# Expert block of a gated cross-attention layer: unsplit down-projections, a POOL that only issues transfers, 16-bit rank products, weight rows in 2 KB pieces

## The chip, the cores and the metric

The kernel runs on all eight NeuronCores of one Trainium2 chip. Each core takes one batch element (512 tokens of 512 channels), and the cores exchange nothing. The metric is the device time of the slowest core in microseconds. Engines are named as in the profile: PE (TensorE), DVE (VectorE), ACT (ScalarE), POOL (GpSimd) and SP (SyncE).

## The reference

For each of 8 batch elements, x and ctx are 512x512 float32:

1. Cross-attention: layer norm of x, 16 heads of 32 from x to ctx, output projection with bias; the result times tanh(g_xattn) is added to x.
2. A second block on the layer norm of the new x: causal attention with RMS norm, a latent of 64 for keys and values, rotary parts, 16 heads; output projection, residual.
3. A mixture of experts on the RMS-normed rows y:

```
logits = y @ Wgate + bias;  the two largest of 8, softmax over the two
shared  = (silu(y @ sWg) * (y @ sWu)) @ sWd          # inner width 256
routed  = sum over the 2 chosen experts e:  p_e * (silu(y @ Wg[e]) * (y @ Wu[e])) @ Wd[e]
```

The sum of 2 and 3, times tanh(g_ffn), is added to x. Nearly everything in the change lies in part 3.

## The kernel before

Each engine's program is written out by hand in one block and ordered by semaphores; there is no planner. What an engine does next is the next instruction of its own list, so a wait holds up all that stands behind it.

**Split products.** A float32 product is done as three products of a format that TensorE multiplies faster (fp32r). Each operand is stored twice: `main`, a rounded copy that ACT writes, and `rest`, the operand less `main`, which DVE or POOL writes. `TERMS` lists the pairs main x main, rest x main, main x rest, and `split_sum` (the function around L53) runs them over the 128-row chunks. A product in plain float32 appears in the profile as two records.

**The shared expert and the routing.** After the second attention, PE turns the rows y (L1634), multiplies them by gate and up weights of the shared expert (`wide`), computes the logits and turns them (L1737). DVE picks the two experts of each token (from L1165). `ranks` (L1668 to L1673) counts on PE how many tokens before each one chose the same expert: one product with a strictly triangular 0/1 matrix and ten with an all-one matrix, all float32, 22 records. DVE turns the ranks into places in 15 slots of 128 rows (up to L1224); `rows_and_shares` (L1681) gives each slot its row numbers and shares, and DVE stores them (L1232, L1234). The hidden rows of the shared expert are split into `hT` (ACT `hidden_main`, L849; POOL `hidden_rest`, L566), and `down(t)` multiplies them by the split down weights into four banks. L1137 adds y to the base rows `x_tok`; L1277 and L1283 add the shared expert.

**The slots.** An expert is served in slots: the first eight slots belong to the eight experts, the other seven are for experts with more than 128 tokens, and `starts` holds, in registers read by `value_load`, where their weights lie. ORDER = (4, 0, 1, 2, 3, 5, 6, 7) is the order of the first eight. For slot i:

- POOL gathers 128 rows from DRAM (`gather`, L549, an indirect transfer). Buffers alternate, so `gather(i)` waits until PE has turned slot i - 2 (`s_turned`).
- PE turns them (`turn_rows`, L1690), ACT copies (L822), DVE writes the rest (L1252).
- ACT writes the main part of gate and up weights in two halves (L806), DVE the rest in two (L1247); ACT (L815) and POOL (L541, `rest_of_down`) do the same for the down weights.
- PE multiplies in two parts of six records each (`gate_up`, L1702); ACT applies silu (L829), DVE multiplies (L1259), PE turns the result (L1715), ACT and DVE split it (L836, L1263).
- `s_down` is six records at the helper's line L53 with 512 columns. DVE scales the result by the shares (`take_rows`, L1272).
- POOL adds the rows to the output in DRAM (`scatter`, L559, an indirect transfer with addition). `scatter(i)` waits for `take_rows(i)` and until the scatter before has landed, as two slots may name one row.

PE's list for iteration i is: first part of `gate_up(i)`, `turn_hidden(i - 1)`, `turn_rows(i + 1)`, second part of `gate_up(i)`, `s_down(i - 1)`. POOL's list for i is: `scatter(i - 2)`, `gather(i + 2)`, `rest_of_down(i)`. Before its loop ACT waits until all four row tiles hold the shared expert, issues them to the output (L864) and reads the seven registers (L866). SP loads the experts' weights (`load_raw`, L315; 12 KB per partition each), the last three once buffers of the shared expert are free.

## Time and profile before

| what | value |
|---|---|
| time, median of 3 runs | 450.96 us (450.4 to 451.26) |
| profiled execution, its own time | 451.08 us |
| its span, slowest core (core 5) | 449.3 us |
| spans of all cores | 446.3 to 449.3 us |
| granted clock, mean of the cores | 0.926 to 0.945 |
| busy, share of the span: PE, DVE, ACT, POOL | 84%, 58%, 40%, 45% |

The page's own busy line is `PE 375.6 (84%) x2876; PEld 254.8 (57%) x2876; DVE 261.5 (58%) x445; ACT 180.7 (40%) x266; POOL 202.9 (45%) x192`. The span runs from the first to the last instruction; the time lies 1.78 us above it. The attentions take the span up to about 270 us, the shared expert and the routing up to about 316 us, and the slots the rest. The granted clock tells which share of TensorE's full clock was given: 1.00 is full, 0.50 half. The chain of waits follows, from the last instruction back, what released each step. Sums of busy time alone don't tell what a change is worth: what counts is what ends last at the place of the change.

### The profile page before, as it was taken

How to read it: one execution, taken by the hardware profiler on the slowest of the kernel's cores; microseconds unless marked ns; L12 is line 12 of the kernel's file. 1: busy time of each engine (PE TensorE's matmuls, PEld its weight loads, DVE VectorE, ACT ScalarE, POOL GpSimd, SP SyncE). 2: the span in 40 equal slices, each digit the busy share in tenths (PEclk: the TensorE clock that was granted, in tenths of full speed). 3: DMA queues.
4: the chain of work that ended last, by engine and by line, in shares of the span. 5: the costliest groups of instructions: out<-in, count | busy, mean ns of one | idle time of the engine just before them, and what ended most of it. 6: DMA issues, size and time to landing. Idle time of an engine off the chain costs nothing.

```text
span 449.3 us, 7153 instructions; the slowest of 8 cores (446.3 to 449.3 us)
## 1 busy us (share of the span) xinstructions
PE 375.6 (84%) x2876; PEld 254.8 (57%) x2876; DVE 261.5 (58%) x445; ACT 180.7 (40%) x266; POOL 202.9 (45%) x192
## 2 busy tenths in 40 slices
PE   3889999999997989999999899696586697596760
PEld 2666653434465867755555476595464575465640
DVE  2565656877268356434554757943383857884830
ACT  2444245655732141233453525212082564463510
POOL 1259700163742333443464328514228566567661
PEclk9899999999998999999999989968897978986896
DMA  8952110020000000064000059302965334334243
GB/s 203 297 181 71 20 75 1 2 74 23 1 0 1 1 1 1 0 205 173 1 2 3 1 145 351 156 29 76 292 240 82 61 49 79 60 53 87 48 49 45
DMA packets 8768, 36.39 MB, mean 81 GB/s; under 512 B 1312, under 2 KB 1312, under 8 KB 6816
## 3 DMA queue, kind: packets, MB, share of 16 engines
q1 hardware_dynamic: 3744, 25.18, 17.5%
q0 software_dynamic: 3600, 8.14, 10.7%
q10 hardware_dynamic: 1392, 2.62, 1.5%
q8 instruction: 23, 0.38, 0.4%
q14 instruction: 9, 0.07, 0.1%
HBM read 29.39 MB, written 6.55 MB: 80 GB/s over the span
## 4 chain that ended last, share of the span: by engine, by line
PE 55%; DVE 13%; DMA 10%; issue 7%; POOL 6%; ACT 5%; ACTq 1%; DVEq 1%; POOLq 0%; SPq 0%
PE banks L53 15%; PE banks L1355 10%; PE banks L1363 7%; DMA v<-rows_of_y,row_at 6%; PE banks L1450 5%; PE banks L1437 5%; PE banks L1459 4%; PE banks L1702 3%; DMA out<-sums,row_at 3%; DVE arena L1247 3%; DVE x_tok L1137 2%; DMA stage<-in_ctx 2%; POOL out L559 2%; ACT arena L806 1%; PE banks L1690 1%
## 5 line engine op out<-in xcount | busy, mean ns | idle before, releaser
L943 DVE TENSOR_REDUCE neg_max<-banks 128x1 f32<-128x512 f32 (+3 forms) x128 | 69.0, 585 | 41.9 <-PE banks L1367 27.0
L686 ACT ACTIVATE prob<-banks 128x1024 f32<-128x1024 f32 (+3 forms) x64 | 54.3, 862 | 66.2 <-PE banks L1355 65.9
L1363 PE MATMUL banks<-qk 32*128 32x512 f32 (+2 forms) x384 | 60.4, 395 | 0.2
L1702 PE MATMUL banks<-arena 128*128 128x512 f32 x180 | 55.0, 447 | 3.4 <-DVE arena L1252 3.4
L1355 PE MATMUL banks<-qk 32*128 32x512 f32 (+2 forms) x384 | 50.4, 392 | 4.5 <-ACT prob L686 1.8
L1247 DVE TENSOR_TENSOR arena<-raws,arena 128x1024 fp32r<-128x1024 f32 x28 | 47.8, 1748 | 6.7 <-ACT arena L806 6.7
L1355 PEld LDWEIGHTS banks<-qk 32*128 32x128 f32 x384 | 27.7, 183 | 38.2 <-issue 20.1
L1702 PEld LDWEIGHTS banks<-arena 128*128 128x128 f32 x180 | 37.1, 214 | 11.9 <-DVE arena L1252 4.3
L53 PE MATMUL banks<-xT,arena 128*128 128x512 f32 (+1 forms) x180 | 41.1, 382 | 1.8 <-ACT v L616 1.1
L541 POOL TENSOR_TENSOR arena<-raws,arena 128x1024 fp32r<-128x1024 f32 x15 | 37.5, 2499 | 10.0 <-ACT arena L815 8.6
L559 POOL DMA_INDIRECT out<-sums,row_at x15 | 23.9, 1590 | 37.3 <-DVE sums L1272 30.1
L1363 PEld LDWEIGHTS banks<-qk 32*128 32x128 f32 x384 | 33.5, 183 | 5.9 <-DVE neg_max L943 3.6
L53 PEld LDWEIGHTS banks<-xT,arena 128*128 128x128 f32 x180 | 31.4, 188 | 9.2 <-ACT v L616 1.9
L471 POOL TENSOR_SCALAR_AFFINE_SELECT prob<-prob 128x256 f32<-128x256 f32 x32 | 13.4, 423 | 43.3 <-ACT prob L686 43.1
L53 PE MATMUL banks<-arena,turned_parts 128*128 128x512 f32 x90 | 29.0, 468 | 3.5 <-issue 2.3
L1690 PE MATMUL banks<-ident,v 128*128 128x128 f32 x60 | 11.2, 317 | 24.7 <-DMA v<-rows_of_y,row_at 24.7
L806 ACT ACTIVATE arena<-raws 128x1024 fp32r<-128x1024 f32 (+2 forms) x29 | 29.9, 1084 | 0.0
L1437 PE MATMUL banks<-prob,v 128*32 128x512 f32 (+3 forms) x256 | 29.4, 531 | 0.0
L1450 PE MATMUL banks<-prob,ones 128*32 128x512 f32 (+3 forms) x256 | 29.3, 534 | 0.0
L1459 PE MATMUL banks<-arena,oT 128*128 128x512 f32 x96 | 24.8, 412 | 2.9 <-DVE oT L988 2.9
L53 PEld LDWEIGHTS banks<-arena,turned_parts 128*128 128x128 f32 x90 | 21.2, 239 | 10.0 <-issue 2.5
L822 ACT ACTIVATE arena<-banks 128x512 fp32r<-128x512 f32 x15 | 9.0, 598 | 43.6 <-PE banks L1690 34.6
(219 smaller groups left out, 690.3 us busy)
## 6 DMA issues: line engine op xcount, KB each, us to landing
raws<-in_experts SPq DMA_DIRECT2D x8, 1536.0 KB, 16.1
stage<-in_Wq SPq DMA_DIRECT2D x2, 1024.0 KB, 5.6
stage<-in_ctx SPq DMA_DIRECT2D x2, 512.0 KB, 6.6
prob<-in_W_k SPq DMA_DIRECT2D x2, 512.0 KB, 10.7
x_tok<-in_x SPq DMA_DIRECT2D x1, 1024.0 KB, 14.9
stage<-in_W_q SPq DMA_DIRECT2D x2, 512.0 KB, 18.1
v<-in_W_v SPq DMA_DIRECT2D x1, 1024.0 KB, 18.1
stage<-in_W_proj SPq DMA_DIRECT2D x1, 1024.0 KB, 19.0
```

Of the source, the lines that this page charges most:

```text
L53: last = pe.matmul(out, stationary(a, k), moving(b, k), start=(n == 0), stop=(n == 3 * len(chunks) - 1))
L541: nc.gpsimd.tensor_tensor(w[:, 1, GU:WE], raw[:, GU:WE], w[:, 0, GU:WE].bitcast(F32), ALU.subtract).then_inc(s_d_rest, 1)
L686: nc.scalar.activation(prob[:, k % 2, 2 * p:2 * p + 2, q0:], banks[:, 2 * p:2 * p + 2, at:at + T - q0], ACT.Exp, scale=(D2 if causal else ...
L806: nc.scalar.activation(w[:, 0, at], raw[:, at], ACT.Copy).then_inc(s_gu_main, 1)
L943: nc.vector.tensor_reduce(neg_max_of[:, h:h + 1, t], bank[at][:, 0:(t + 1) * P if causal else T], AX_X, ALU.max, negate=True).then_inc(s.m ...
L1247: nc.vector.tensor_tensor(w[:, 1, at], raw[:, at], w[:, 0, at].bitcast(F32), ALU.subtract).then_inc(s_gu_rest, 1)
L1355: return pe.matmul(to, *terms[n], start=(n == 0), stop=(n == len(terms) - 1))
L1363: return pe.matmul(to[:, 0:width], *terms[n], start=(n == 0), stop=(n == len(terms) - 1 and not causal), skip_group_check=causal)
L1437: last = pe.matmul(bank[PV_BANK][head(h), first:], v[:, k, c:c + HD], prob[:, place % 2, h, first:], start=(place == 0), stop=(place == TT ...
L1450: last = pe.matmul(bank[SUM_BANK][head(h), first:], ones[:], prob[:, place % 2, h, first:], start=(place == 0), stop=(place == TT - 1), sk ...
L1459: product = pe.matmul(bank[out_bank[t]], oT[:, a_, g, t * P:(t + 1) * P], w[:, b_, g, :], start=(g == 0 and n == 0), stop=(g == G - 1 and ...
L1702: last = pe.matmul(bank[i % 2], pT[i % 2][:, a_, k], w_[:, b_, 2 * k * I:2 * (k + 1) * I], start=(k == 0 and n == 0), stop=(k == KC - 1 an ...
```

## The change

- `down` and `s_down` multiply in plain float32, straight from `hidden` and from the loaded weights: two products instead of six. With this go the split of the down weights (ACT L815, POOL L541, DVE L1141) and of the hidden rows (ACT L849, POOL L566, DVE L1263). PE now reads the seven registers too, ahead of its loop.
- POOL's list in the slots holds gathers and scatters alone, and `gather(i + 2)` now stands ahead of `scatter(i - 2)`. The first slot's gate and up rests (POOL L575) move to DVE, in two halves.
- In DVE's loop `take_rows` stands between the two halves of the weights' rest.
- `ranks` has 0/1 operands of 16 bits: one product and four instead of eleven in float32.
- DVE's base rows (L1137) move from ahead of the routing to behind it.
- The expert weights' load is given a limit of 2048 on a row's pieces. The load of expert 5 waits for `down_sum`, as `down` now reads `hidden` itself.

```diff
-            sp.dma_start(raw_of(e), w_experts[e + 1]).then_inc(raws_in[e], 16)
+            sp.dma_start(raw_of(e), w_experts[e + 1], max_dma_last_dim=2048).then_inc(raws_in[e], 16)
-        sp.wait_ge(hid_rest, 2)
+        sp.wait_ge(down_sum, TT)
...
-        def rest_of_down(i, raw):
-
-            pool.wait_ge(s_d_main, SEEN + i + 1)
-            w = expert_w[(i + 1) % 2]
-            nc.gpsimd.tensor_tensor(w[:, 1, GU:WE], raw[:, GU:WE], w[:, 0, GU:WE].bitcast(F32),
-                                    ALU.subtract).then_inc(s_d_rest, 1)
...
-        pool.wait_ge(s_gu_main, SEEN + 1)
-        w = expert_w[1]
-        nc.gpsimd.tensor_tensor(w[:, 1, 0:GU], raw_of(ORDER[0])[:, 0:GU], w[:, 0, 0:GU].bitcast(F32),
-                                ALU.subtract).then_inc(s_gu_first, 1)
-        hidden_rest(0)
         pool.wait_ge(y_stored, 16)
         pool.wait_ge(zeros_out, 32)
         pool.wait_ge(rows_ready, SEEN + 1)
         gather(0)
-        hidden_rest(1)
         gather(1)
-        pool.wait_ge(over_ready, SEEN + 1)
-        starts = [nc.gpsimd.value_load(over_from[0:1, n:n + 1], min_val=0, max_val=(E - 1) * WE) for n in range(E - 1)]
         for i in range(SLOTS):
             if i == 2:
                 pool.wait_ge(stored, TT * 16)
+            if i + 2 < SLOTS:
+                gather(i + 2)
             if i >= 2:
                 scatter(i - 2)
-            if i + 2 < SLOTS:
-                if i:
-                    gather(i + 2)
-            if i < E:
-                rest_of_down(i, raw_of(ORDER[i]))
-            else:
-                rest_of_down(i, raws[:, bass.ds(starts[i - E], WE)])
-            if i == 0:
-                gather(2)
         scatter(SLOTS - 2)
         scatter(SLOTS - 1)
         pool.wait_ge(scattered, 16 * SLOTS)
...
-        def s_d_main_of(i, raw):
-
-            w = expert_w[(i + 1) % 2]
-            if i == 1:
-                act.wait_ge(down_sum, TT)
-            elif i:
-                act.wait_ge(s_down_sum, SEEN + i - 1)
-            nc.scalar.activation(w[:, 0, GU:WE], raw[:, GU:WE], ACT.Copy).then_inc(s_d_main, 1)
...
-        hidden_main(0)
-        s_d_main_of(0, raw_of(ORDER[0]))
-        hidden_main(1)
         s_gu_mains(1, raw_of(ORDER[1]))
...
-            if 0 < i < SLOTS:
-                s_d_main_of(i, raw_for(i))
...
-        for t in range(TT):
-            nc.vector.scalar_tensor_tensor(out=x_tok[:, t], in0=y[:, t], scalar=tgf[:, 1:2], in1=x_tok[:, t],
-                                           op0=ALU.mult, op1=ALU.add).then_inc(base_ready, 1)
-
-        dve.wait_ge(d_main, 1)
-        nc.vector.tensor_tensor(expert_w[0][:, 1, GU:WE], d_raw, expert_w[0][:, 0, GU:WE].bitcast(F32),
-                                ALU.subtract).then_inc(d_rest, 1)
...
+        def rest_of_gu(i, raw, parts=(0, 1)):
+
+            w = expert_w[(i + 1) % 2]
+            for n in parts:
+                at = slice(n * GU // 2, (n + 1) * GU // 2)
+                dve.wait_ge(s_gu_main, SEEN + 2 * i + n + 1)
+                nc.vector.tensor_tensor(w[:, 1, at], raw[:, at], w[:, 0, at].bitcast(F32),
+                                        ALU.subtract).then_inc(s_gu_rest, 1)
...
+        rest_of_gu(0, raw_of(ORDER[0]), (0,))
...
+        rest_of_gu(0, raw_of(ORDER[0]), (1,))
...
-        def rest_of_hidden(i):
-            dve.wait_ge(sh_main, SEEN + i + 1)
-            nc.vector.tensor_tensor(sT[i % 2][:, 1], bank[4 + i % 2][:, 0:I].rearrange("p (j c) -> p j c", j=IC),
-                                    sT[i % 2][:, 0].bitcast(F32), ALU.subtract).then_inc(sh_rest, 1)
...
+        def shared_sum(t):
+
             dve.wait_ge(down_sum, t + 1)
+            dve.wait_ge(base_ready, TT)
             nc.vector.scalar_tensor_tensor(out=x_tok[:, t], in0=banks[:, 4 + t, :], scalar=tgf[:, 1:2],
                                            in1=x_tok[:, t], op0=ALU.mult, op1=ALU.add).then_inc(added, 1)
+
+        for t in range(TT):
+            nc.vector.scalar_tensor_tensor(out=x_tok[:, t], in0=y[:, t], scalar=tgf[:, 1:2], in1=x_tok[:, t],
+                                           op0=ALU.mult, op1=ALU.add).then_inc(base_ready, 1)
+        shared_sum(0)
+        shared_sum(1)
         rest_of_rows(0)
         rest_of_gu(1, raw_of(ORDER[1]))
-        for t in range(2, TT):
-            dve.wait_ge(down_sum, t + 1)
-            nc.vector.scalar_tensor_tensor(out=x_tok[:, t], in0=banks[:, 4 + t, :], scalar=tgf[:, 1:2],
-                                           in1=x_tok[:, t], op0=ALU.mult, op1=ALU.add).then_inc(added, 1)
+        shared_sum(2)
+        shared_sum(3)
         dve.wait_ge(over_ready, SEEN + 1)
...
             if i:
                 s_hidden_of(i - 1)
             if i and i + 1 < SLOTS:
-                rest_of_gu(i + 1, raw_for(i + 1))
+                rest_of_gu(i + 1, raw_for(i + 1), (0,))
             if i >= 2:
                 take_rows(i - 2)
-            if i:
-                rest_of_hidden(i - 1)
+            if i and i + 1 < SLOTS:
+                rest_of_gu(i + 1, raw_for(i + 1), (1,))
             if i + 1 < SLOTS:
                 rest_of_rows(i + 1)
...
-            split_sum(pe, banks[:, 4 + t, :], lambda a_, j: hT[:, a_, j, t * P:(t + 1) * P],
-                      lambda a_, j: w[:, a_, GU + j * C:GU + (j + 1) * C], range(IC)).then_inc(down_sum, 1)
+            for j in range(IC):
+                last = pe.matmul(bank[4 + t], hidden[:, j, t * P:(t + 1) * P], d_raw[:, j * C:(j + 1) * C],
+                                 start=(j == 0), stop=(j == IC - 1))
+            last.then_inc(down_sum, 1)
...
-            one = ones_row[:].bitcast(F32)
-            flat_both = spare[:, 1376:1408]
-            pe.matmul(bank[0][:, 0:TT * E], before_it, flat_both, start=True, stop=False)
-            for t in range(TT - 1):
-                for later in range(t + 1, TT):
-                    pe.matmul(bank[0][:, later * E:(later + 1) * E], one, both[:, t], start=False, stop=(later == TT - 1 and t == TT - 2))
+            pe.matmul(bank[0][:, 0:(TT + 1) * E], strict, both_b, start=True, stop=True)
             for t in range(TT):
-                last = pe.matmul(bank[0][:, TT * E:TT * E + E], one, both[:, t], start=(t == 0), stop=(t == TT - 1))
+                later = TT - t
+                last = pe.matmul(bank[0][:, (t + 1) * E:(TT + 1) * E].rearrange("p (t e) -> p t e", t=later), one_b,
+                                 both[:, t:t + 1].broadcast_to([P, later, E]), start=False, stop=True,
+                                 skip_group_check=True)
             last.then_inc(rank_sum, 1)
...
             pe.wait_ge(s_hidden_done, SEEN + i + 1)
-            if i >= 2:
-                pe.wait_ge(sh_rest, SEEN + i - 1)
-            else:
+            if i < 2:
                 pe.wait_ge(added, TT)
...
-            pe.wait_ge(sh_rest, SEEN + i + 1)
-            pe.wait_ge(s_d_rest, SEEN + i + 1)
+            raw = raw_of(ORDER[i]) if i < E else raws[:, bass.ds(starts[i - E], WE)]
+            pe.wait_ge(sh_main, SEEN + i + 1)
             if i >= 2:
                 pe.wait_ge(s_taken, SEEN + i - 1)
-            w_ = expert_w[(i + 1) % 2]
-            split_sum(pe, bank[6 + i % 2], lambda a_, j: sT[i % 2][:, a_, j],
-                      lambda b_, j: w_[:, b_, GU + j * C:GU + (j + 1) * C], range(IC)).then_inc(s_down_sum, 1)
+            for j in range(IC):
+                last = pe.matmul(bank[6 + i % 2], sT[i % 2][:, j], raw[:, GU + j * C:GU + (j + 1) * C],
+                                 start=(j == 0), stop=(j == IC - 1))
+            last.then_inc(s_down_sum, 1)
...
-        pe.wait_ge(hid_rest, 1)
-        pe.wait_ge(d_rest, 1)
+        pe.wait_ge(hidden_done, 1)
+        pe.wait_ge(d_in, 16)
         pe.wait_ge(logit_read, 1)
         down(0)
         down(1)
         rows_and_shares()
-        pe.wait_ge(hid_rest, 2)
+        pe.wait_ge(hidden_done, 2)
         down(2)
         down(3)
         turn_rows(0)
+        pe.wait_ge(over_ready, SEEN + 1)
+        starts = [pe.value_load(over_from[0:1, n:n + 1], min_val=0, max_val=(E - 1) * WE) for n in range(E - 1)]
         for i in range(SLOTS + 1):
```

## Rows read from the trace of the kernel before

**Rows 1.** Waits, 320 to 450 us: engine line <- releaser: total us, times, longest.
```profile
POOL out L559 <- DVE sums L1272: 30.1, 10, 3.7
```

**Rows 2.** Chain of waits, one turn of two slots: start us, us, what.
```profile
387.08 4.66 DMA v<-rows_of_y,row_at
...
399.03 1.21 DVE arena L1247
...
403.05 4.90 DMA v<-rows_of_y,row_at
```

**Rows 3.** Timeline, 384 to 450 us: start us, us, engine line op out<-in xcount.
```profile
395.62 2.39 POOL L541 TENSOR_TENSOR arena<-raws,arena 128x1024 fp32r<-128x1024 f32 x1
395.78 4.46 DVE L1247 TENSOR_TENSOR arena<-raws,arena 128x1024 fp32r<-128x1024 f32 x2 [0.62 <-ACT arena L806]
```

**Rows 4.** Chain of waits, its end.
```profile
424.88 4.86 DMA out<-sums,row_at
...
430.53 4.53 DMA out<-sums,row_at
...
441.30 1.56 POOL out L559
```

**Rows 5.** Line 559, the scatters, landing times.
```profile
DMA to landing us min/median/max: 4.5/4.9/5.1
```

**Rows 6.** Line 549, the gathers, landing times.
```profile
DMA to landing us min/median/max: 4.3/5.0/11.2
```

**Rows 7.** Windows of core 5: stretch, length, busy of PE, PEld, DVE, ACT, POOL, clock, DMA, GB/s.
```profile
62.00:90.00 28.00, 27.92 (x287) 11.61 (x279) 20.08 (x30) 15.25 (x17) 1.28 (x1) 1.00 0.01 1
...
391.00:407.00 16.00, 11.90 (x48) 9.00 (x48) 12.73 (x15) 8.30 (x12) 10.50 (x6) 0.89 0.40 64
```

**Rows 8.** Chain of waits ahead of the slots.
```profile
277.87 9.41 DVE x_tok L1137 x4
...
291.33 0.64 PE banks L1668 x2
...
294.49 1.71 PE banks L1673 x8
```

**Rows 9.** Timeline, 262 to 296 us.
```profile
283.52 0.41 PE L1737 MATMUL banks<-ident,o_norm 8*128 8x8 f32 x4
...
283.86 3.13 PE L53 MATMUL banks<-oT,arena 128*128 128x256 f32 x24
...
288.34 0.18 DVE L1165 TENSOR_TENSOR sums<-banks,ebias 128x32 f32<-128x32 f32 x1
```

**Rows 10.** Timeline, 60 to 80 us, engine PE: float32 products, then the next group.
```profile
69.92 1.06 PE L1437 MATMUL banks<-prob,v 128*32 128x512 f32 x8
70.91 0.50 PE L1355 MATMUL banks<-qk 32*128 32x512 f32 x2
```

**Rows 11.** Timeline, 295 to 345 us.
```profile
303.99 0.35 DVE L1224 TENSOR_TENSOR spare<-spare,pick 128x60 f32<-128x60 f32 x2
...
305.36 1.86 PE L1681 MATMUL banks<-spare,v 128*128 128x30 f32 x16
...
308.52 1.11 POOL L549 DMA_INDIRECT v<-rows_of_y,row_at  x1 [6.75 <-DVE share L1234]
...
319.57 1.40 DVE L1283 SCALAR_TENSOR_TENSOR x_tok<-banks,tgf,x_tok 128x512 f32<-128x512 f32 x2
...
325.38 0.60 ACT L822 ACTIVATE arena<-banks 128x512 fp32r<-128x512 f32 x1 [8.72 <-issue]
...
326.75 1.65 PE L1702 MATMUL banks<-arena 128*128 128x512 f32 x6 [1.98 <-DVE arena L1252]
...
330.29 1.53 PE L53 MATMUL banks<-arena,turned_parts 128*128 128x512 f32 x6
...
331.66 1.53 PE L1702 MATMUL banks<-arena 128*128 128x512 f32 x6
...
336.87 1.64 POOL L559 DMA_INDIRECT out<-sums,row_at  x1 [3.73 <-DVE sums L1272]
```

63 lines of the change are left out of this document (18 added, 45 removed).

## The prediction

> **What bounds the kernel now.** I read the waits of the last 130 us first. The longest total is POOL's: before the scatters it stands 30.1 us in ten waits for DVE's scaled rows [rows 1]. The chain of waits shows why this matters. In one turn of two slots it goes from a gather's landing (4.66 us) over PE, ACT and DVE to DVE's weight subtraction, from there to a scatter, and from POOL's scatter to the next gather, 4.90 us again; the gathers' data come at 391.74 and at 407.95, so a slot costs 8.1 us [rows 2]. A gather's data are late because in POOL's list the gather stands behind a scatter, and the scatter behind DVE. Part of DVE's lateness is POOL's doing: two subtractions that take 1.21 us each undisturbed [rows 2] took 4.46 us while POOL's subtraction of the down weights (2.39 us) ran [rows 3]. That is 2.0 us of stall. At the end the chain is made of scatters alone: starts at 424.88, 430.53 and, two scatters on, 441.30, so 5.65 and twice 5.39 us for one [rows 4]. Each waits until the one before has landed, which takes 4.5 to 5.1 us, median 4.9 [rows 5]. Over the whole loop the scatters run from 336.87 [rows 11] to 441.30, 14 steps of 7.46 us. PE is busy 11.90 us of 16, DVE 12.73, POOL 10.50 [rows 7]: no engine is full, the loop of waits is the bound.
>
> **The change, part by part: the time ahead of the slots.** DVE spends 9.41 us on the four base rows of line 1137 [rows 8], beside POOL's multiplications and its first-slot subtraction. DVE comes to the logits at 288.34 only, though PE turned them at 283.52 + 0.41 = 283.93 [rows 9]. Both the base rows and the subtraction of line 1141 go from here, so DVE starts at 284.0. From there to the first rank record PE needed 291.33 - 288.34 = 2.99 us, by way of the picks, an exponential and a silu [rows 8, 9]: now 287.0. PE has finished 24 wide records by 286.99 [rows 9], so its stall of 4.3 us is gone and nothing else is late.
>
> The ranks took from 291.33 to 294.49 + 1.71 = 296.20, 4.9 us for 22 records [rows 8]. Five 16-bit products have no like in size; the nearest are 16 narrow float32 records in 1.86 us, 0.12 each [rows 11]. Five of these give 0.6, my value; the ends are 0.3 and 1.8 us. Ranks end at 287.6. The other 36 wide records at 3.13 / 24 = 0.13 each [rows 9] end at 292.3.
>
> An unsplit product of 512 columns: four float32 products of 32 output rows, side by side in the array, hold PE from 69.92 to 70.91, with the clock at 1.00 [rows 7, 10]. I take 0.88 us for one of full width, as four side by side take the time of one. The ends are a quarter of it (0.22, if the four ran one after another) and twice it (1.76, at half clock). `down(0)` and `down(1)` are then 4 x 0.88 = 3.5 us, to 295.8. DVE's side, unshortened, needs 304.34 - 296.20 = 8.1 us after the ranks [rows 8, 11]: 295.7. Behind it come the hidden half and the new first subtraction of 1.21 us; they end near 297.7, when the narrow records (1.86) end too. So this added work costs nothing; if they ended earlier by 1 us, it would cost 1. The gather followed these records by 308.52 - (305.36 + 1.86) = 1.3 us [rows 11]: now 299.0, instead of 308.52.
>
> The gather lands 5.0 us later [rows 6], at 304.0. PE ended its last two `down` at 301.2. The turn (0.5, from the 0.12 a record), copy and subtraction (326.75 - 325.38 = 1.4 [rows 11]) give 305.9. DVE's moved base rows are four sums of 0.70 (line 1283: two in 1.40 [rows 11]) and with the second subtraction, the slot numbers and two shared sums they end about 304.1: hidden under the gather's landing, and 1 to 2 us on the path if the gather is fast. Then two subtractions (2.4) and two sums (1.4): 309.7, where before it was 320.97. From there to the second slot's first product ACT issues four transfers, reads seven registers, copies: 326.75 - 320.97 = 5.8 us [rows 11], unchanged, so 315.5. PE's own seven reads stand behind `turn_rows(0)`; even with all 4.4 us that ACT takes (325.38 - 320.97) they end at 308.9, and 3.3 us of products are done by then plus 3.3, before 315.5. **The slots start 11.2 us earlier.**
>
> The loads of experts 5 to 7 start near 301 and 303, not 311, now behind `down_sum`. They meet the second gather as before, when a gather took 11.2 us [rows 6]. It is issued at 300.2 and needed near 309. Smaller pieces should let it through sooner; between nothing and 2 us, and I take nothing. The trace has no load of these weights in pieces; the same bytes in other pieces are hidden, as expert 5 is due only in the sixth slot, some 15 us after the loads end.
>
> **The slots.** With full clock the iteration from 326.75 to 331.66 is 4.91 us on PE, of which the six records of the split down are 331.66 - 330.29 = 1.37 [rows 11]. Two unsplit products cost 1.76 (0.44 to 3.5), so PE needs 5.3 us a slot. DVE needs half of 12.73 less 2.0 of stall and less two rests of the hidden rows (about 0.4 each): 4.9. ACT loses two down copies of about 1 us and needs 3.1. POOL keeps two issues, 1.6 for the scatter [rows 11] and 1.0 to 1.9 for the gather.
>
> What is late next is the scatter. It still waits for the landing of the one before, whatever POOL does meanwhile. The new order puts the gather into that wait, and the gather no longer stands behind DVE. So a slot costs one scatter: 4.9 us landing [rows 5] and the 0.7 us that POOL takes from there to the next start, as in the steps of 5.65 and 5.39 without a gather between [rows 4]. I take 5.65; the ends are 5.3 (PE, or the shortest landing plus 0.7) and 6.5, with the gather's issue in the step.
>
> The first scatter came 336.87 - 326.75 = 10.1 us after the second slot's first product [rows 11]. DVE's stall of 2.0 goes, PE's longer down adds 0.4, so 8.4: it starts at 323.9. The output transfers that it waits for are issued from 304.2 to 310, 6 us or more before the old loop's, and have 14 us. Fourteen steps of 5.65 are 79.1: the last scatter starts at 403.0. From its start to the span's end it took 449.3 - 441.3 = 8.0, so the span is 411.0, and the execution, 1.8 us above its span, 412.8. It read 451.08 before, 0.1 over the median, so nothing is to be shifted. **Forecast: 413 us.** Of the 38 us, 11.2 come ahead of the slots, 1.7 before the first scatter and 25 in its 14 steps.
>
> The new constants of POOL (two more fills) lie inside the second attention, where PE is fully busy, and are worth nothing.
>
> **The rivals.**
>
> PE paces the slots. If scatters land in their shortest time (4.5 + 0.7 = 5.2 us), PE's 5.3 binds. For it: the last two steps, with no gather between, took 5.39 [rows 4]. Against it: the median landing. It gives 413 - 14 x 0.35 = 408 us.
> The Trainium skill (DMA: Bandwidth & Descriptors, Anatomy of one DMA) fits a transfer issued by POOL as 2.0 us plus its bytes over 436 GB/s; for 256 KB that is an estimate of 2.6 us, and PE would bind clearly, which is this case. By that rule the scatters would not be the bound; the trace has not one of 15 below 4.5 us [rows 5], so I keep the rows.
>
> The gather enters the scatter's step. Both go through POOL and one queue, and the gather takes 1 to 1.9 us to issue. A step is then 5.65 + 0.9 = 6.5 us, and the time 413 + 14 x 0.9 = 425. For it: in the old loop a scatter never had a gather waiting and DVE's subtractions beside it. Against it: landings with a gather behind are within the same 4.5 to 5.1 us.
>
> The unsplit down costs twice, 3.5 us, because the clock is granted at half: before, the loop had 0.89 and half-speed stretches after each wait [rows 7]. PE then needs 4.91 - 1.37 + 3.5 = 7.0 us a slot: 413 + 14 x 1.35 = 432.
>
> Slower than before: DVE holds POOL's writing of transfers. A gather's issue of about 1.0 us became 1.9 beside DVE's subtraction, and DVE was held by POOL in turn [rows 3]. If both subtractions (2.4 us) hold each scatter's issue and the gather, now ahead of it in the list, adds its 1.0, a step is 5.65 + 2.4 + 1.0 = 9.1 us: 413 + 14 x 3.4 = 461. It decides from 413 + 14 x 2.7 = 451, that is from steps of 8.4 us. Against it: every scatter's issue took 1.6 us, and the landing did not follow the issue's length.
> The Trainium skill (SBUF — State Buffer, SBUF: two separate sides) speaks for this rival: it makes the port pair of DVE and GpSimd an exclusive lock, which also keeps GpSimd from writing descriptors. By that rule the trace's 4.46 us for 2.4 us of work is such a lock; that the lock stretches a scatter's landing no row shows.
>
> The change does not do what it says: the gathers still wait, as `stored` or a late turn holds POOL's list. POOL's first gather behind `stored` is the fifth, due near 328; the output transfers would have to land after 322. Then only the front's 11 us come: 440.
>
> **How the numbers follow.** Forecast 0.60, PE paces 0.12, gather in the step 0.17, half clock 0.04, list still held 0.03, slower 0.03, and 0.01 for gains lost without a trace. The likeliest is 413. The front may be off by 3 us either way (ranks, float32 price, the gather among the loads). The range goes from 408 less 3 to 425 plus 2: 405 to 427, and leaves out about 0.15. A measurement of this kernel tells 0.2% (0.9 us) from no change. Faster 0.96, within 0.2% 0.01, slower 0.03.
>
> **What would show it.** Line 559: 15 scatters, first start near 324, steps near 5.65, landings 4.9; POOL waits for the scatter before, not for DVE. Line 549: gathers waited for by PE hardly ever. Line 1681 near 296, the first gather near 299. In `s_down` four records in about 1.76 us, PE 5.3 us a slot with the clock near 1. DVE's subtractions all at 1.2 us. The prediction is wrong if scatters step by more than 6 us, if PE waits for gathers, or if the front gains less than 8 us.

## The result and the profile after

Before: 450.96 us, the median of three executions. After: **417.2 us median** (414.6 to 418.1 in four executions), a ratio of 0.924 with a 95% interval of 0.919 to 0.930. The forecast was 413, range 405 to 427. The profiled execution of the changed kernel took 418.14 us, its slowest core (core 0) had a span of 416.4, and the eight spans reach from 406.5 to 416.4. Their mean is 411.9, so the slowest lies 4.5 us above the mean, where before it was 1.5 (449.3 against 447.8). Where core 0 alone is shown below, the mean of the eight cores stands beside it if it says something else. Executions in which the cores of a die had a lower granted clock and a longer span than the others are left out of every comparison here.

The page of the changed kernel: busy time, share, instructions of each engine, and the DMA queue of the loads (packets, MB, share).

```profile
PE 361.1 (87%) x2821; PEld 231.5 (56%) x2821; DVE 236.2 (57%) x431; ACT 165.3 (40%) x249; POOL 164.3 (39%) x176
...
q1 hardware_dynamic: 8864, 25.18, 19.7%
```

The same 25.18 MB went in 3744 packets before, so the loads do go in smaller pieces.

Its waits from 300 us to the end (engine line <- releaser: total us, times, longest):

```profile
POOL out L550 <- DMA out<-sums,row_at: 39.3, 13, 4.1
...
POOL v L540 <- DVE share L1179: 17.3, 1, 17.3
...
DVE sums L1204 <- DMA out<-sums,row_at: 11.1, 5, 4.9
```

The row that answers to [rows 1] is gone: POOL no longer stands before its scatters (line 550 now) for DVE, it stands for the scatter before. Even DVE waits for that landing, five times. The scatters' landing times (least, median, most), which answer to [rows 5]:

```profile
DMA to landing us min/median/max: 4.6/4.9/6.2
```

The chain of waits from 311 us, start us, us, what:

```profile
311.42 11.81 DMA out<-x_tok
...
324.95 5.38 DMA out<-sums,row_at
...
331.12 4.92 DMA out<-sums,row_at
```

No gather and no product stands in it any more, against the turn in [rows 2]; it is one scatter behind another, each starting 0.8 us after the landing of the last. It begins with the four transfers of `x_tok` to the output, which land only at 323.2. The timeline shows that they hardly hold the scatter all the same (start us, us, engine line op out<-in xcount, [idle before <-releaser]):

```profile
323.49 1.15 POOL L540 DMA_INDIRECT v<-rows_of_y,row_at  x1 [7.83 <-DMA out<-x_tok]
323.74 0.74 DVE L1204 TENSOR_SCALAR sums<-banks,share 128x512 f32<-128x512 f32 x1
...
324.95 2.18 POOL L550 DMA_INDIRECT out<-sums,row_at  x1 [0.30 <-issue]
```

The rows that the first scatter adds are ready at 323.74 + 0.74 = 324.48, and the gather ahead of it is issued by 324.64. So of POOL's 7.83 us of waiting for the transfers 0.2 us lie on the path. On four of the eight cores (1, 3, 4 and 7) the first scatter waits for DVE's rows, on the other four the gather ends 0.2 us after them.

The timeline of core 0, three stretches (start us, us, engine line op out<-in xcount):

```profile
285.46 0.41 PE L1671 MATMUL banks<-ident,o_norm 8*128 8x8 f32 x4
...
285.91 0.19 DVE L1109 TENSOR_TENSOR sums<-banks,ebias 128x32 f32<-128x32 f32 x1 [6.10 <-PE banks L1671]
...
288.92 0.19 PE L1606 MATMUL banks<-spare_b 128*128 128x40 bf16 x1
...
288.95 0.24 PE L1609 MATMUL banks<-spare_b 128*128 128x32 bf16 x4
...
293.44 3.60 PE L1597 MATMUL banks<-sums,prob 128*128 128x512 f32 x8
...
296.88 1.87 PE L1619 MATMUL banks<-spare,v 128*128 128x30 f32 x16
...
300.04 1.32 POOL L540 DMA_INDIRECT v<-rows_of_y,row_at  x1 [17.29 <-DVE share L1179]
...
300.86 2.73 DVE L1215 SCALAR_TENSOR_TENSOR x_tok<-stage,tgf,x_tok 128x512 f32<-128x512 f32 x4
...
319.56 1.64 PE L1637 MATMUL banks<-arena 128*128 128x512 f32 x6
...
324.72 1.64 PE L1637 MATMUL banks<-arena 128*128 128x512 f32 x6
...
367.13 1.22 DVE L1105 TENSOR_TENSOR arena<-raws,arena 128x1024 fp32r<-128x1024 f32 x1
367.16 2.64 POOL L550 DMA_INDIRECT out<-sums,row_at  x1 [4.14 <-DMA out<-sums,row_at]
...
373.78 1.22 DVE L1105 TENSOR_TENSOR arena<-raws,arena 128x1024 fp32r<-128x1024 f32 x1
373.81 2.64 POOL L550 DMA_INDIRECT out<-sums,row_at  x1 [2.71 <-DMA out<-sums,row_at]
```

First stretch: DVE stood idle 6.10 us ahead of the logits, where before it came late [rows 8, 9]; the ranks are done 0.27 us after they begin (288.92 to 289.19, the start of what follows them in the chain); the first gather is issued at 300.04 (mean of the cores 297.9, against 308.7 before). Second: PE's iteration is 324.72 - 319.56 = 5.16 us. Third: two scatters whose issue took 2.64 us, where the median issue is 1.58, each begun 0.03 us after the start of a subtraction of DVE. Over the eight cores 27 of the 120 issues are long (1.72 to 2.64 us), and each of them began while such a subtraction ran and ended 1.4 to 1.5 us after it. An issue that began ahead of the subtraction kept its 1.58 us.

How the scatters stand, the mean of eight cores: the first starts at 321.3 us (338.2 before), the 14 steps between the starts take 5.89 us each (7.24 before), the last starts at 403.8 (439.7). The steps one by one: 7.03, 5.76, 5.81, 6.17, 5.90, 5.87, 6.37, 5.79, 5.86, 5.76, 5.76, 5.47, 5.49, 5.40. On core 0 they average 5.96.

### The profile page after: what moved, and what is told of

Read it like the earlier page. It is cut to its first block, busy times and chain, and to the rows that moved or that the text cites. A ratio compares the mean times of both kernels' runs of the same rounds, so it can differ in the third digit from the quotient of the medians.

```text
span 416.4 us, 6985 instructions; the slowest of 8 cores (406.5 to 416.4 us)
## 1 busy us (share of the span) xinstructions
PE 361.1 (87%) x2821; PEld 231.5 (56%) x2821; DVE 236.2 (57%) x431; ACT 165.3 (40%) x249; POOL 164.3 (39%) x176
## 3 DMA queue, kind: packets, MB, share of 16 engines
q1 hardware_dynamic: 8864, 25.18, 19.7%
q0 software_dynamic: 3600, 8.14, 10.8%
## 4 chain that ended last, share of the span: by engine, by line
PE 54%; DMA 25%; DVE 6%; issue 6%; POOL 5%; ACT 3%; DVEq 1%; SPq 0%; POOLq 0%; ACTq 0%
DMA out<-sums,row_at 17%; PE banks L53 15%; PE banks L1293 11%; PE banks L1301 8%; PE banks L1388 6%; PE banks L1375 5%; PE banks L1397 4%; DMA prob<-in_W_k 3%; DMA out<-x_tok 3%; DMA v<-rows_of_y,row_at 1%; PE banks L1305 1%; POOL arena L358 1%; POOL prob L467 1%; PE banks L1597 1%; ACT prob L655 1%
## 5 line engine op out<-in xcount | busy, mean ns | idle before, releaser
L550 POOL DMA_INDIRECT out<-sums,row_at x15 | 27.1, 1809 | 42.7 <-DMA out<-sums,row_at 39.3
L1637 PEld LDWEIGHTS banks<-arena 128*128 128x128 f32 x180 | 33.6, 194 | 18.6 <-issue 10.9
L1105 DVE TENSOR_TENSOR arena<-raws,arena 128x1024 fp32r<-128x1024 f32 x30 | 36.5, 1220 | 7.2 <-ACT arena L769 7.2
L540 POOL DMA_INDIRECT v<-rows_of_y,row_at x15 | 18.2, 1213 | 39.1 <-DVE share L1179 17.3
L769 ACT ACTIVATE arena<-raws 128x1024 fp32r<-128x1024 f32 (+1 forms) x30 | 30.0, 1050 | 4.4 <-PE banks L53 4.4
L467 POOL TENSOR_SCALAR_AFFINE_SELECT prob<-prob 128x256 f32<-128x256 f32 x32 | 14.3, 453 | 42.0 <-ACT prob L655 41.9
L1658 PE MATMUL banks<-raws,v 128*128 128x512 f32 (+1 forms) x60 | 29.5, 615 | 0.6 <-ACT v L790 0.6
L911 DVE RECIPROCAL o_norm<-sums 128x128 f32<-128x128 f32 (+1 forms) x18 | 21.8, 1210 | 7.4 <-ACT sums L684 7.4
L386 POOL TENSOR_TENSOR o_norm<-sums,o_norm 128x512 f32<-128x512 f32 x6 | 7.8, 1304 | 41.2 <-DVE o_norm L911 41.2
L1397 PEld LDWEIGHTS banks<-arena,oT 128*128 128x128 f32 x96 | 17.9, 192 | 9.9 <-DVE oT L931 3.7
## 6 DMA issues: line engine op xcount, KB each, us to landing
stage<-in_W_q SPq DMA_DIRECT2D x2, 512.0 KB, 19.6
```

The costliest lines, as they stand in the source:

```text
L769: nc.scalar.activation(w[:, 0, at], raw[:, at], ACT.Copy).then_inc(s_gu_main, 1)
L1105: nc.vector.tensor_tensor(w[:, 1, at], raw[:, at], w[:, 0, at].bitcast(F32), ALU.subtract).then_inc(s_gu_rest, 1)
L1397: product = pe.matmul(bank[out_bank[t]], oT[:, a_, g, t * P:(t + 1) * P], w[:, b_, g, :], start=(g == 0 and n == 0), stop=(g == G - 1 and ...
L1637: last = pe.matmul(bank[i % 2], pT[i % 2][:, a_, k], w_[:, b_, 2 * k * I:2 * (k + 1) * I], start=(k == 0 and n == 0), stop=(k == KC - 1 an ...
L1658: last = pe.matmul(bank[6 + i % 2], sT[i % 2][:, j], raw[:, GU + j * C:GU + (j + 1) * C], start=(j == 0), stop=(j == IC - 1))
```

## The experiments

All are compared with the kernel before, which ran beside them (450.2 to 451.5 us median).

| kernel | us | ratio, 95% interval |
|---|---|---|
| before, gather ahead of the scatter | 445.2 | 0.988 (0.984 to 0.993) |
| before, loads in pieces | 451.12 | 1.001 (0.998 to 1.004) |
| after | 417.2 | 0.924 (0.919 to 0.930) |
| after, gather behind the scatter | 422.2 | 0.935 (0.930 to 0.939) |
| after, base rows ahead of the routing | 417.17 | 0.926 (0.922 to 0.930) |
| after, float32 ranks | 418.07 | 0.926 (0.921 to 0.931) |
| after, whole rows of 12 KB | 421.96 | 0.935 (0.932 to 0.938) |
| the same, three loads later | 422.35 | 0.936 (0.931 to 0.941) |
| after, six gathers only | 413.78 | 0.916 (0.913 to 0.919) |
| after, short subtractions | 414.66 | 0.919 (0.915 to 0.923) |
| after, two arrays to add to, not summed | 403.15 | 0.892 (0.889 to 0.895) |
| the same, summed | 413.58 | 0.918 (0.913 to 0.922) |
| the same, summed, three loads later | 412.36 and 412.83 | two executions only |

### Which is worth more: the order in POOL's list, or POOL's work

**The old kernel with the new order.**

```
+            if i and i + 2 < SLOTS:
+                gather(i + 2)
             if i >= 2:
                 scatter(i - 2)
-            if i + 2 < SLOTS:
-                if i:
-                    gather(i + 2)
```

> The kernel before with one thing changed: in POOL's loop the gather of slot i + 2 stands ahead of the scatter of slot i - 2. POOL still subtracts the down weights. Theory (the place of the gather broke the loop of waits): the gather leaves the loop, but POOL's own work of 1.6 + 1.0 to 1.9 + 2.4 us and the locking with DVE stay, so a slot costs about 6.5 us instead of 7.5, time about 437. Rival (POOL's subtraction beside DVE was the brake, the order is nothing): 449 to 452.

Measured: 445.2 us, a gain of some 6, and not the 14 expected, and not nothing either, as by the rival. The steps are 7.2 us, eleven in a row on every core. The chain of waits shows what paces them:

```profile
376.73 3.50 DVE arena L1246
380.23 0.56 issue
380.79 1.21 DVE arena L1246
```

The gathers are out of the way, but DVE isn't: its first subtraction of the slot takes 3.50 us instead of 1.21, beside POOL's subtraction. The order alone moves the bound from the gathers to DVE.

**The new kernel with the old order.**

```
+            if i >= 2:
+                scatter(i - 2)
             if i + 2 < SLOTS:
                 gather(i + 2)
-            if i >= 2:
-                scatter(i - 2)
```

> The changed kernel with one thing undone: in POOL's loop the gather stands behind the scatter again. Theory (order is the larger part): the loop gather, PE, DVE, scatter, gather is back, without DVE's 2 us of stall in two slots: about 7.0 us a slot instead of 6.0, so 14 x 1.0 more, about 431. Rival (the scatters' landings pace it in any order, and the gather behind a scatter is still early enough): 417 to 419.

Measured: 422.2 us, 5 more than the changed kernel, between my theory's 431 and the rival's 417 to 419. The first scatter comes at the same time (321.4), the steps are 6.28 us. The chain of this kernel alternates:

```profile
353.04 2.31 POOL out L550
355.35 0.30 issue
355.65 4.26 DMA v<-rows_of_y,row_at
...
365.67 5.00 DMA out<-sums,row_at
```

So the gathers are back in the chain, but a turn is short, most likely because POOL no longer subtracts there. The two gains add: the order is worth 5 to 6 us in either kernel (451.0 to 445.2, 422.2 to 417.2), and all the other parts together are worth some 28 in either order (445.2 to 417.2, 451.0 to 422.2). The experiments below find about 4.8 of these 28 in the loads' pieces, about 1 in the ranks and nothing in the base rows' move. The 22 or so that are left were not taken apart: they belong to the unsplit products, to POOL's subtractions that go with them, to the first slot's subtraction that moved to DVE, and to the new place of `take_rows`. No run here has one of these without the others.

### The time ahead of the slots

**Base rows back ahead of the routing**, POOL's work still gone:

```
+        for t in range(TT):
+            nc.vector.scalar_tensor_tensor(out=x_tok[:, t], in0=y[:, t], ...)     (line 1080)
...
-        for t in range(TT):
-            nc.vector.scalar_tensor_tensor(out=x_tok[:, t], in0=y[:, t], ...)     (line 1215)
```

> The changed kernel with DVE's four base rows back ahead of the routing. Theory (their 9.4 us before were made by POOL's first-slot subtraction, which is gone): they take 3 to 5 us, end by 285.5 where the logits come at 285.9, and the time stays within 1 us of 417. Rival (the move itself brought the 4.3 us): 421.

Measured: 417.17 us, no difference. On its timeline:

```profile
277.31 5.96 POOL L556 TENSOR_TENSOR prob<-prob,w_of 128x512 f32<-128x512 f32 x4
...
279.33 5.14 DVE L1080 SCALAR_TENSOR_TENSOR x_tok<-stage,tgf,x_tok 128x512 f32<-128x512 f32 x4
...
285.51 0.19 DVE L1112 TENSOR_TENSOR sums<-banks,ebias 128x32 f32<-128x32 f32 x1 [1.04 <-PE banks L1671]
```

The four sums that took 9.41 us before [rows 8] take 5.14, and DVE still waits 1.04 us for the logits. POOL isn't idle beside them: its four multiplications (L556) run until 283.27. What is gone is the first slot's subtraction, 5.04 us on POOL before. The same four sums take 2.73 us in the changed kernel, where POOL only issues gathers beside them (300.86 in the timeline above). So DVE came to the logits in time because POOL's first-slot subtraction had left that place and DVE's own subtraction of line 1141 was gone; the sums could have stayed.

**Float32 ranks in the new place:**

```
-            pe.matmul(bank[0][:, 0:(TT + 1) * E], strict, both_b, start=True, stop=True)
+            pe.matmul(bank[0][:, 0:TT * E], before_it, flat_both, start=True, stop=False)
...
+                    pe.matmul(bank[0][:, later * E:(later + 1) * E], one, both[:, t], ...)
```

> The changed kernel with the rank products in float32 as before (22 records instead of 5). Theory (PE's work between ranks and the first gather is on the path): 22 records at 0.12 to 0.22 us at full clock are 2.6 to 4.8 us against 0.3, so the time is 2 to 4.5 us longer, 419.5 to 421.5. Rival (the scatters' landings or the output transfers take it up again): 417.

```profile
288.27 0.41 PE L1604 MATMUL banks<-spare 128*128 128x32 f32 x2
288.51 1.48 PE L1607 MATMUL banks<-spare,ones_row 128*128 128x8 f32 x12
289.85 1.04 PE L1609 MATMUL banks<-spare,ones_row 128*128 128x8 f32 x8
```

Measured: 418.07 us. The 22 records take 289.85 + 1.04 - 288.27 = 2.6 us, not the 4.9 of [rows 8]. The granted clock makes the difference (stretch, length, busy of PE, PEld, DVE, ACT, POOL, clock, DMA, GB/s; first the kernel before, then this run):

```profile
291.30:296.20 4.90, 4.87 (x23) 4.87 (x24) 0.00 (x0) 0.47 (x1) 0.00 (x0) 0.50 0.33 120
...
288.00:291.00 3.00, 3.00 (x27) 2.81 (x26) 0.15 (x2) 0.70 (x2) 0.00 (x0) 1.00 0.88 328
```

Before, PE had stood idle for 4.3 us and the ranks ran at half clock, 0.50 and so 1.2 GHz; here PE comes to them straight from other products and the clock is full, 1.00 and so 2.4 GHz. So about half of the ranks' gain was the stall's end. The first gather comes 2.6 us later than in the changed kernel (300.5 against 297.9, means), the first scatter 2.8 later, and the last only 0.9 later (404.7 against 403.8): the steps fall from 5.89 to 5.75, and 2.0 us come back. Of these, 0.4 lie in the first step (6.60 against 7.03), which meets the end of the weights' loads. The other 1.6 lie in later steps, of which 12 take over 6.15 us on the eight cores, against 19; why fewer are long was not tried. The 0.9 us between the medians lies between both theories' values and within what the two intervals leave open.

### The loads in pieces, priced at nothing

**Whole rows of 12 KB in the changed kernel:**

```
-            sp.dma_start(raw_of(e), w_experts[e + 1], max_dma_last_dim=2048).then_inc(raws_in[e], 16)
+            sp.dma_start(raw_of(e), w_experts[e + 1]).then_inc(raws_in[e], 16)
```

> The changed kernel with the expert weights loaded in whole 12 KB rows. Theory (these loads are hidden, only the second and third gather and the output transfers meet them): within 1.5 us of the changed kernel, about 417. Rival (12 KB packets hold the output transfers, which hold POOL's fifth gather and with it the first scatter): the first scatter 3 to 5 us later, about 421.

Measured: 421.96 us, the rival's value. The transfers to the output (engine, form, KB each, median us to landing; core 6):

```profile
out<-x_tok ACTq DMA_DIRECT2D x4, 256.0 KB, 17.0
```

Over the cores it is 15.4 to 17.0 us. In pieces it is 8.0 to 10.5 on the five cores for which the profile has a median, and the last transfer of core 0 took 11.8. Now they do hold the first scatter, on every core; on core 0 of this run its rows are ready at 323.6:

```profile
322.87 0.74 DVE L1204 TENSOR_SCALAR sums<-banks,share 128x512 f32<-128x512 f32 x1
...
326.66 0.95 POOL L540 DMA_INDIRECT v<-rows_of_y,row_at  x1 [10.87 <-DMA out<-x_tok]
327.92 1.64 POOL L550 DMA_INDIRECT out<-sums,row_at  x1 [0.30 <-issue]
```

The first scatter comes at 325.6 instead of 321.3, mean of the cores, and that is most of the difference. The last comes 5.9 us later (409.7 against 403.8), as the steps take 6.01 us instead of 5.89; 29 issues behind the first are long here, against 19. It raises a question: do these transfers cost time as such, or does whatever stands beside a load with 12 KB rows?

**The same with the last three experts' loads held** until the four transfers have landed:

```
         sp.wait_ge(down_sum, TT)
+        sp.wait_ge(stored, TT * 16)
         load_raw(5)
```

> The changed kernel with whole rows of 12 KB (421.96 us) and the last three experts' loads held until the four transfers of x_tok to the output have landed. If whole rows cost 4.7 us because those transfers queue behind the weights' packets, their landing comes from 15.4 to 17.0 us down to about 6 us, the first scatter stands at 321 us (mean of the cores) or ahead of it, and the time is 416 to 418 us. Rival (the pieces help in another way, in the loads or in the gathers): it stays at 421 to 422 us.

The landing came down to 2.1 to 2.3 us, below the 6 expected, and the first scatter to 320.2, as expected; the time did not: 422.35 us, the rival's value. Its chain of waits has the reason:

```profile
322.22 10.55 DMA out<-sums,row_at
...
333.57 4.95 DMA out<-sums,row_at
```

The loads now run beside the first scatter, which takes 8.4 to 11.7 us to land; the first step is 10.6 us, mean of the cores, against 7.03 in the changed kernel, and the other 13 are 2.1 us longer in all. So my theory had the cause right (small transfers land late beside the loads) and the remedy wrong: the 4.5 MB must pass somewhere, and here they pass beside the first scatter. Pieces shorten what each of these transfers waits; moving the loads only changes which waits. The pieces have a price of their own: the last three loads land after 18.1 to 23.7 us (medians of the cores) in pieces and after 14.8 to 18.1 whole. Nothing waits for them here.

**Pieces in the old kernel**, the same edit alone:

> The kernel before, with the experts' weight rows in 2 KB pieces and nothing else. The theory: pieces pay in the new kernel because the rows of x1 + shared expert reach the output sooner and POOL's first scatter waits for nothing else; in the old kernel POOL still adds and gathers ahead of that scatter, and the steps after it are set by POOL and DVE, so at most part of it shows: 448 to 451 us against 451. Rival: the pieces are worth the same 4.7 us wherever they stand: 446 to 447 us.

Measured: 451.12 us in ten executions, ratio 1.001 (0.998 to 1.004): nothing that can be told from noise. The output transfers of this run:

```profile
out<-x_tok ACTq DMA_DIRECT2D x4, 256.0 KB, 9.6
```

They land sooner here as well (13.0 us median before), but the old first scatter waited for DVE's sums [rows 11] and came at 337.6, against 338.2. The pieces are worth 4.8 us (421.96 to 417.2) only where nothing else holds the first scatter.

### What lengthens the steps from 5.65 to 5.9

**Six gathers only**: slots 6 to 14 use the rows of slots 4 and 5, so nine gathers and their transfers are left out.

```
-            if i + 2 < SLOTS:
+            if i + 2 < 6:
```

> The changed kernel with only six gathers; slots 6 to 14 turn the rows of slots 4 and 5 again. Theory (DVE's subtractions beside POOL's issues made the long scatter steps of 6.2 to 7 us): steps from the fifth scatter on hardly shorter than 5.96 in the mean, time within 2 us of 417. Rival (the gather in the same queue made them long): steps of 5.6, time 411 to 413.

**Short subtractions**: from the fourth slot on DVE writes 64 of the 1024 columns of each rest, the other columns' rests are those of earlier experts.

```
-                at = slice(n * GU // 2, (n + 1) * GU // 2)
+                at = slice(n * GU // 2, (n + 1) * GU // 2 if i < 3 else n * GU // 2 + 64)
```

> The changed kernel with DVE writing only 64 of 1024 columns of each half of the weights' rest from slot 3 on, the rest of it is left out. Theory (DVE's subtraction beside POOL's issue makes the long steps): every scatter's issue takes 1.6 us, steps are 5.6 in the mean, 14 x 0.35 less, about 412. Rival (the gather or the other cores make them long): steps as before, 417.

The scatters of the three kernels by line (count | busy us, mean ns | idle before it): the changed kernel, then six gathers, then short subtractions.

```profile
L550 POOL DMA_INDIRECT out<-sums,row_at x15 | 27.1, 1809 | 42.7 <-DMA out<-sums,row_at 39.3 <-issue 3.4
```

```profile
L550 POOL DMA_INDIRECT out<-sums,row_at x15 | 24.9, 1660 | 55.1 <-DMA out<-sums,row_at 54.8 <-issue 0.3
```

```profile
L550 POOL DMA_INDIRECT out<-sums,row_at x15 | 23.7, 1579 | 45.3 <-DMA out<-sums,row_at 41.2 <-issue 3.2 <-DVE sums L1204 0.9
```

Times: 413.78 and 414.66 us, 3.4 and 2.5 less than the changed kernel; steps 5.73 and 5.77 us, means of the cores. The executions with short subtractions (413.3 to 416.1) overlap those of the changed kernel (414.6 to 418.1), so that gain rests on the steps as much as on the time. Of steps over 6.15 us behind the first, the eight cores have 19 in the changed kernel, 9 with few gathers and 5 with short subtractions. With short subtractions every issue is back at 1.55 to 1.64 us, so the long issues are DVE's doing. Both times lie between the values of theory and rival: taking out either one gives about 3 us. The two shares can't be added, as they overlap: without the nine gathers only 8 issues behind the first are long, against 19, and that is 1.0 us a core of the 2.2 us that the steps lose. Neither touches the first step (7.35 and 7.41), not even with its issue back at 1.64 us; it is the one that meets the end of the loads.

### What comes next: two arrays to add to

Odd slots go to a second array in DRAM, and each scatter waits for the one before last. The second array is not added to the output at the end.

```
-            if i:
-                pool.wait_ge(scattered, 16 * i)
-            nc.gpsimd.indirect_dma_start(out, ...)
+            if i >= 2:
+                pool.wait_ge(landed[i % 2], 16 * (i // 2))
+            nc.gpsimd.indirect_dma_start((out, second)[i % 2], ...)
```

> The changed kernel with the scatters of odd slots added to a second array in DRAM, each waiting only for the scatter before the last; the sum of the two arrays is left out. Theory (the landing of the scatter before is what paces the slots): PE takes over with 5.15 to 5.3 us a slot, last scatter some 9 to 11 us earlier, about 407. Rival (POOL, the gathers or the port pace it): 415 to 418.

Measured: 403.15 us, below both. The first eleven steps are 5.0 to 5.3 us on all cores, with one of 6.5, and the last three are shorter still (4.3, 4.7 and 2.8). The chain of this kernel is PE's alone:

```profile
379.78 1.38 PE banks L1638 x6
381.17 0.22 PE banks L1649 x2
381.39 0.44 PE banks L1629 x4
381.82 1.39 PE banks L1638 x6
383.21 1.72 PE banks L1659 x4
```

1.38 + 0.22 + 0.44 + 1.39 + 1.72 = 5.15 us: PE's slot. The bound that "PE paces the slots" named is real and stands 0.5 to 0.7 us a slot below the scatters. Its scatters land more slowly when two are under way, a median of 5.5 to 5.6 us here and in the summed kernel below, and nearly every issue is long, 2.31 us. Neither matters, as the next scatter no longer waits for them.

**Summed at the end**, so that all is computed: the second array is zeroed early, and one transfer adds it to the output.

```
+        pool.dma_start(out[0:T], second[0:T], accum_op=ALU.add, max_dma_last_dim=4096).then_inc(merged, 16)
```

> The changed kernel with the odd slots scattered to a second, zeroed array in DRAM, each scatter waiting for the one before last, and the whole sum kept this time: at the end one transfer of 1 MB adds the second array to the output. 403.15 us without that sum, plus the 1 MB, read and added: four times the 256 KB of a scatter that lands in 4.6 us, less its fixed part, 8 to 13 us, less some 0.5 us, so 410 to 416 us; below 417.2 us it would be the fastest that computes everything. Rival: adding in one long transfer takes as long as four scatters one behind another (18 us): 421 us, no gain.

Its chain, and the final transfer (KB, us to landing):

```profile
393.52 6.06 DMA out<-sums,row_at
...
399.86 1.01 POOL out L578
...
out<-second POOLq DMA_DIRECT2D x1, 1024.0 KB, 8.2
```

Measured: 413.58 us (413.4 to 413.7 in four executions, where the changed kernel had 414.6 to 418.1), so this is the fastest kernel here that computes everything, though the two intervals in the table overlap a little. The sum costs 10.4 us: on this core it can't begin before the last scatter lands at 399.6, and takes 8.2 us to land after its issue, 8.1 to 11.0 over the cores. Of the 14 us that the second array gains, about 3.6 stay.

**Summed, with the three loads later** (the wait of the experiment above):

> The same as merged, with the last three experts' loads held until x_tok's transfers to the output have landed. If these transfers (8 to 10.5 us beside the loads, in pieces) still hold the first scatter, they land in about 6 us and the time falls by a further 1 to 3 us against merged. Rival: with pieces and two targets the first scatter isn't what sets the end any more, TensorE is: within 0.5 us of merged.

The two executions that can be compared took 412.4 and 412.8 us, so 0.8 to 1.2 less than without the wait; with two that is too little to call it a gain. The first scatter came 0.7 us sooner (321.0 against 321.7), the first three steps took 0.6 us more in all.

## Why the prediction came out as it did

The front, the loop of scatters as the new bound and the price of the unsplit product came as forecast. Two terms did not: the step of a scatter was taken too small, and the pieces of the loads were priced at nothing, where they carry 4.8 us. That the total lies so near is in part luck. In the mean of the cores the first scatter came 2.6 us ahead of the forecast and the 14 steps took 3.4 us more, so the last scatter started at 403.8 for 403.0. The mean of the spans is 411.9 us for a forecast of 411.0; the slowest core, which sets the time, lost 5.4.

**DVE's start and the ranks.** Expected at 284.0 and 287.0, they came at 285.9 and 288.9 on core 0, whose logits were turned 1.9 us later; from the logits to the ranks it is 3.0 us, as forecast. The ranks took 0.27 us, under the 0.6 and just below the range's 0.3. The 4.3 us were put down to the ranks' form; 2.3 of them belong to the stall's end and the clock, as the float32 ranks show.

**The base rows' move** was named as a part of DVE's early start. It is worth nothing. What helped is that POOL's first-slot subtraction no longer runs beside them and that DVE's subtraction of line 1141 is gone.

**The unsplit product.** 0.88 us taken from four narrow ones side by side, whose row gives 70.91 - 69.92 = 0.99; the prediction has no reason for the step from one to the other. Four products and what follows start 296.88 - 293.44 = 3.44 us apart, 0.86 each, and two of a slot take 1.72. The value held, closer than its row; the ends of 0.22 and 1.76 are out.

**The first gather**, 299.0 forecast, came at 297.9 (mean), 300.0 on core 0. The front's gain is 10.8 us to the gather, against 9.5 in the working.

**The loads in pieces.** This step failed. The argument looked at when the weights are due, and not at the four transfers of `x_tok` that share the time with them. These were given 14 us and said to have time. They had it by a hair, and only through the pieces: on core 0 they took until 323.2, and the first scatter's rows were ready at 324.5. Without the pieces it comes 4.3 us later, and the time is 422. The rival of a held list had the right place. Its condition ("land after 322") was met on core 0, but cost 0.2 us there, as the rows came no sooner. With whole rows its price is a late first scatter, and not that all gains go.

**The slots' start and the first scatter.** The second slot's first product, forecast at 315.5, came at 317.5 on core 0, of which 1.9 are that core's later logits; the mean of the cores is 315.0. From there to the first scatter it took 7.45 us on core 0 and 6.3 in the mean, forecast 8.4 (the working's own terms, 10.1 - 2.0 + 0.4, give 8.5): 324.95 on core 0, mean 321.3, for 323.9.

**The scatter's step.** This is the mis-sized term. Forecast 5.65, measured 5.96 on core 0, so 14 steps take 83.4 us instead of 79.1. These 4.3 us and 1.0 for the first scatter are the way from 412.8 to the profiled 418.14. The step was taken from two at the end of the old loop [rows 4], where no gather, no weights' load and hardly a subtraction stands beside a scatter. The last three steps of the changed kernel are again 5.47, 5.49 and 5.40. Those before pay for three things: the first for the loads (7.03 us, 1.4 over), the others for gathers and for DVE's subtractions, whose shares overlap.

**The lock of DVE and POOL.** The slower rival had a real mechanism and too large a size. POOL's issue at 367.16 meets a subtraction that ends at 368.35 and takes 2.64 us, 1.06 more than alone; in the old loop no scatter's issue was long (1.64 us at most). It happens where the scatter's start falls on a running subtraction, four times on core 0, not at each. The Trainium skill (SBUF — State Buffer, SBUF: two separate sides) describes an exclusive lock on the ports that DVE and GpSimd share, and says that GpSimd can't write descriptors while DVE runs an operation in a 2-port mode. The trace agrees that one waits for the other, for the issue ends 1.45 us after DVE's subtraction; whether this subtraction runs in such a mode no run here shows. The prediction said that the landing did not follow the issue's length. Counted from the issue's start it does here: 5.9 us for the two scatters with issues of 2.64 us, 4.6 to 4.9 for those with 1.58, save one.

**PE paces the slots** was the right next bound: 5.15 us, 5.3 forecast. The scatters' landings were hardly ever short enough for it (4.3 us the shortest over the cores, 4.9 the median). The estimate of 2.6 us by the Trainium skill (DMA: Bandwidth & Descriptors, Anatomy of one DMA) is about half of that median, and the trace has no scatter near it.

**The end.** From the last scatter's start to the span's end 416.4 - 408.35 = 8.05 us, forecast 8.0; the execution is 1.74 us above its span, forecast 1.8.

One longer step, from 360.13 on core 0, with an issue of 1.58 us and a landing of 6.23, has no running subtraction at its start and no load beside it. The seventh step, which this is, is the longest but the first in the mean of the cores too (6.37 us), and stays long with short subtractions (6.20). Its cause stays open.

## What to carry to other kernels

When a serial chain of transfers becomes the bound, take its step from the stretch of the trace that has the same neighbours, not from the quiet end of the loop: the few quiet steps gave 5.4 to 5.65 us and the busy ones 5.8 to 7.0. A long wait in the chain is no cost by itself: POOL stood 7.8 us for the output transfers, and 0.2 of them mattered. Look at every small transfer that shares the queues with a large load, ask which of them the path waits for, and cut the load's rows before moving the load. And undo parts one at a time before giving them credit: here the moved base rows earned nothing, the order 5 us and the pieces 4.8, while some 22 us belong to parts that were only ever changed together.

## What the runs showed of the hardware

- A 256 KB transfer beside loads of 12 KB rows took 15.4 to 17.0 us to land, beside the same loads in 2 KB pieces 8.0 to 10.5 (once 11.8), and with no load 2.1 to 2.3. The last three loads themselves land later in pieces, 18.1 to 23.7 us against 14.8 to 18.1.
- A scatter that adds 256 KB lands in 4.9 us with no other scatter under way, 5.5 with another to a different array, and up to 11.7 beside 12 KB rows (medians, but for the last).
- A scatter's issue that began while DVE subtracted two SBUF operands ended 1.45 us after the subtraction: 1.58 us became 1.72 to 2.64. One that began ahead of the subtraction was not lengthened.
- DVE's four sums took 2.73 us beside POOL's gather issues, 5.14 beside its multiplications, 9.41 beside multiplications and a subtraction.
- 22 records of narrow float32 products took 2.6 us at a granted clock of 1.00 and 4.9 at 0.50, behind a stall of 4.3 us; five 16-bit ones took 0.27.
- A plain transfer of 1 MB that adds DRAM to DRAM landed in 8.1 to 11.0 us, where four scattering ones of 256 KB, one behind another, take 4 x 4.9 = 19.6 us.
